# Four early groups of pairs among the last tables, the copy of turned matches moved to VectorE, and one identity sum per tile moved to GpSimd

### Which function is being tuned?

```python
def _L1_conv_ref(local_feat, ...):          # feat: (n = 1024 pixels, 256)
    A = einsum(norm, W, norm).reshape(b, n, t, nd)
    top_A = jnp.argmax(A, axis=-1)           # one match per pixel and row
    top_feat = local_feat[b, t, top_A]       # (n, 32 rows, 256)
    y = conv(top_feat, conv_w, 'VALID', groups=c) + conv_b   # 7 taps, 26 rows out
    ln = (y - mu) * lax.rsqrt(var + LN_EPS) * ln_gamma + ln_beta
    act = jnp.where(ln >= 0, ln, NEG_SLOPE * ln)
    return mean(act, axis=1)
x = x + _L0_conv_ref(_gn(x), ...)
x = x + _L1_conv_ref(_gn(x), ...)
```

### What does the change do?

Four groups of pairs (`EARLY_GROUPS`) are put into the order after tables 17, 19, 21 and 23, so their pairs 0 to 7 use banks 0 to 3; tables from 16 on go to two banks, 4 and 7, instead of four, and the ring of GpSimd's parts has four places for tables 8 to 25. All stages of the matches of tile 1 now lie among the tables. The copy of turned matches of tiles 2 to 7 is done by VectorE, after its part of the same group, and no longer by ScalarE. Of each tile one pair and not two is summed by TensorE, and GpSimd adds the other.

```diff
--- before.py
+++ after.py
@@ -46,6 +46,9 @@
 
 TOK_BANK, SMALL_BANK = 4, 7
 Y_BANKS, NEAR_BANK = 5, 5
+EARLY_GROUPS = {17: 0, 19: 1, 21: 2, 23: 3}
+EARLY_PAIRS = 2 * len(EARLY_GROUPS)
+MIXING = min(EARLY_GROUPS) - 1
 
 ALL_PAIRS = TILES * PAIRS
 GROUPS = ALL_PAIRS // 2
@@ -58,10 +61,29 @@
 NEAR_STAGES = {"sim0": 0, "sim1": 1, "turn": 3, "count": 4}
 NEAR_BEFORE = 9
 
-NEAR_FIRST = {7: (0, "sim0"), 9: (0, "sim1"), 11: (0, "turn"), 13: (0, "count"), 19: (1, "sim0"), 22: (1, "sim1")}
-NEAR_SECOND = {0: "turn", 2: "count"}
+NEAR_FIRST = {7: (0, "sim0"), 9: (0, "sim1"), 11: (0, "turn"), 13: (0, "count"), 18: (1, "sim0"), 20: (1, "sim1"), 22: (1, "turn"), 24: (1, "count")}
 KEYS_AFTER = [3, 4, 5, 6]
 LOWER_FROM = [5, 8]
+
+
+def pair_bank(g):
+
+    return g % 4 if g < EARLY_PAIRS else (g - EARLY_PAIRS - 1) % Y_BANKS
+
+
+def table_bank(n):
+
+    return TABLE_BANKS[n % 4] if n < MIXING else [4, 7][n % 2]
+
+
+def g_place(n):
+
+    return n if n < EARLY_PAIRS else EARLY_PAIRS + n % 4
+
+
+def last_before(place, n):
+
+    return max((m for m in range(n) if place(m) == place(n)), default=None)
 
 
 def near_start(tile):
@@ -87,7 +109,7 @@
 PRELU_LAG = 2
 NEG_SLOPE = 0.01
 LAST_PAIRS = 3
-PE_SUMS = [3, 7]
+PE_SUMS = [5]
 CLOCK_AT_END = {2: 3, 3: 2}
 
 
@@ -122,10 +144,10 @@
             items.append(("keys", KEYS_AFTER.index(n)))
         if n in NEAR_FIRST:
             items.append(("near", *NEAR_FIRST[n]))
-    for p in range(GROUPS + SUM_LAG + 2):
+        if n in EARLY_GROUPS:
+            items.append(("group", EARLY_GROUPS[n]))
+    for p in range(len(EARLY_GROUPS), GROUPS + SUM_LAG + 2):
         items.append(("group", p))
-        if p in NEAR_SECOND:
-            items.append(("near", 1, NEAR_SECOND[p]))
         for tile in range(2, TILES):
             items.extend(("near", tile, stage) for stage, n in NEAR_STAGES.items() if p == near_start(tile) + n)
     return items
@@ -293,7 +315,6 @@
         junk = sb("junk", [P, 8, C], F16)
 
         g_ring = z_ring[:].rearrange("p s u n -> p (s u) n")
-        GR = 2 * ZR
         acc = sb("acc", [P, 2, 2 * C])
         total = sb("total", [P, 2, C])
         out_sb = sb("out_sb", [P, 2, C])
@@ -369,9 +390,6 @@
 
         def load_block(k):
             return x_pix[:, k, :], d["x"][:, k * STRIDE:(k + 1) * STRIDE, :]
-
-        def pair_bank(g):
-            return g % Y_BANKS
 
         def sum_of(tile):
 
@@ -790,19 +808,20 @@
             def table(n):
 
                 i, q = divmod(n, 4)
-                bank = ps[:, TABLE_BANKS[n % 4], :]
-                if n >= 4:
-
-                    if summed_on_pe(n - 4):
-                        pe.wait_ge(S["f_lo_ready"], n - 3)
+                bank = ps[:, table_bank(n), :]
+                before = last_before(table_bank, n)
+                if before is not None:
+
+                    if summed_on_pe(before):
+                        pe.wait_ge(S["f_lo_ready"], before + 1)
                     else:
-                        pe.wait_ge(S["g_summed"], on_vector(n - 4))
+                        pe.wait_ge(S["g_summed"], on_vector(before))
                 rng = slice(q * TERMS, (q + 1) * TERMS)
                 ins = mm(bank, of_tile(i, q), row_terms[rng, :], start=True, stop=not summed_on_pe(n))
                 if summed_on_pe(n):
 
                     pe.wait_ge(S["g_ready"], n + 1)
-                    ins = mm(bank, ident[:], g_ring[:, n % GR, :], start=False, stop=True)
+                    ins = mm(bank, ident[:], g_ring[:, g_place(n), :], start=False, stop=True)
                 ins.then_inc(S["table_ready"], 1)
 
             def keys(n):
@@ -849,11 +868,12 @@
                     pe.wait_ge(ot_mixed[u], (tile // 2 + 1) * 2 * 16)
                 if tile == 0:
                     pe.wait_ge(S["f_lo_ready"], 2 * a + 2)
-                if g in TABLE_BANKS:
-                    pe.wait_ge(S["f_lo_ready"], F_TABLES)
-                if g >= Y_BANKS:
-
-                    pe.wait_ge(S["z_even" if g % 2 else "z_odd"], (g - Y_BANKS) // 2 + 1)
+                before = last_before(pair_bank, g)
+                if before is not None:
+
+                    pe.wait_ge(S["z_odd" if before % 2 else "z_even"], before // 2 + 1)
+                elif pair_bank(g) in TABLE_BANKS:
+                    pe.wait_ge(S["f_lo_ready"], max(n for n in range(F_TABLES) if table_bank(n) == pair_bank(g)) + 1)
                 y = ps[:, pair_bank(g), :]
                 first = ot[:, u, a // 2 if a % 2 == 0 else a // 2 + 1, :]
                 second = ot[:, u, a // 2 + 1, :] if a % 2 == 0 else ot_mix[:, u, a // 2, :]
@@ -1123,15 +1143,15 @@
 
             def low(n):
                 dve.wait_ge(S["f_hi_ready"], n + 1)
-                src = ps[:, TABLE_BANKS[n % 4], :] if summed_on_pe(n) else g_ring[:, n % GR, :]
+                src = ps[:, table_bank(n), :] if summed_on_pe(n) else g_ring[:, g_place(n), :]
                 V.tensor_tensor(f_lo[:, n // 2, n % 2, :], src, f_hi[:, n // 2, n % 2, :], ALU.subtract).then_inc(S["f_lo_ready"], 1)
 
             def table(n):
                 if not summed_on_pe(n):
                     dve.wait_ge(S["g_ready"], n + 1)
                     dve.wait_ge(S["table_ready"], n + 1)
-                    g = g_ring[:, n % GR, :]
-                    V.tensor_tensor(g, g, ps[:, TABLE_BANKS[n % 4], :], ALU.add).then_inc(S["g_summed"], 1)
+                    g = g_ring[:, g_place(n), :]
+                    V.tensor_tensor(g, g, ps[:, table_bank(n), :], ALU.add).then_inc(S["g_summed"], 1)
                 for k in ([n - 1] if n else []) + ([n] if n == F_TABLES - 1 else []):
                     low(k)
 
@@ -1147,6 +1167,9 @@
 
                         dve.wait_ge(S["et_ready"], tile)
                     V.tensor_tensor(eq[:, at], sim, a_max[:, n].unsqueeze(2).broadcast_to([P, ROWS // 2, COLS]), ALU.is_equal).then_inc(S["a_eq"], 1)
+                elif stage == "turn" and tile >= 2:
+                    dve.wait_ge(S["et_ready"], tile + 1)
+                    V.tensor_copy(eq_t[:].rearrange("p t n -> p (t n)"), ps[:, NEAR_BANK, :].bitcast(F16)).then_inc(S["et_copied"], 1)
                 elif stage == "count":
 
                     for n in range(2):
@@ -1348,10 +1371,10 @@
             def table(n):
                 if summed_on_pe(n):
                     act.wait_ge(S["table_ready"], n + 1)
-                    src = ps[:, TABLE_BANKS[n % 4], :]
+                    src = ps[:, table_bank(n), :]
                 else:
                     act.wait_ge(S["g_summed"], on_vector(n))
-                    src = g_ring[:, n % GR, :]
+                    src = g_ring[:, g_place(n), :]
                 A(f_hi[:, n // 2, n % 2, :], src, ACT.Copy).then_inc(S["f_hi_ready"], 1)
                 if n == 0:
                     act.wait_ge(S["nrm_inverse"], 1)
@@ -1360,7 +1383,7 @@
                     scale_keys(1)
 
             def near(tile, stage):
-                if stage == "turn":
+                if stage == "turn" and tile < 2:
                     act.wait_ge(S["et_ready"], tile + 1)
                     A(eq_t[:].rearrange("p t n -> p (t n)"), ps[:, NEAR_BANK, :].bitcast(F16), ACT.Copy).then_inc(S["et_copied"], 1)
 
@@ -1510,15 +1533,16 @@
                     pool.wait_ge(S["f_mixed_first"], 2 * 16)
                 if n == 11:
                     pool.wait_ge(S["f_mixed_rest"], 2 * 16)
-                if n >= GR:
-                    pool.wait_ge(S["f_lo_ready"], n - GR + 1)
+                before = last_before(g_place, n)
+                if before is not None:
+                    pool.wait_ge(S["f_lo_ready"], before + 1)
                 if a % 2 == 0:
                     src, pat = feat[:, a // 2 + ch, :], ch
                 elif ch == 0:
                     src, pat = feat[:, a // 2 + 1, :], 2
                 else:
                     src, pat = f_mixed[:, a // 2, :], 3
-                g = g_ring[:, n % GR, :].rearrange("p (o c) -> p o c", o=2)
+                g = g_ring[:, g_place(n), :].rearrange("p (o c) -> p o c", o=2)
                 G.tensor_tensor(g, w_taps[:, 2 * pat:2 * pat + 2, :], src.unsqueeze(1).broadcast_to([P, 2, C]), ALU.mult).then_inc(S["g_ready"], 1)
 
             def add(g):
```

### Where does the old version spend its time?

One profiled execution on the slowest core, in us unless ns is written; L12 is line 12 of the kernel. 1 busy time (PEld: TensorE's weight loads), 2 busy tenths in 40 slices (PEclk: granted clock), 3 DMA queues, 4 the chain that ended last, 5 costly groups with the idle time before them and its releaser, 6 DMA issues.

```text
span 346.8 us, 7289 instructions; the slowest of 8 cores (345.7 to 346.8 us)
## 1 busy us (share of the span) xinstructions
PE 314.8 (91%) x2578; PEld 181.3 (52%) x2578; DVE 271.9 (78%) x628; ACT 263.2 (76%) x777; POOL 243.5 (70%) x266
## 2 busy tenths in 40 slices
PE   4998899999999989799999989998999999997864
PEld 3794566666666648694333434444444444353333
DVE  2687896978779655849999789797989888988774
ACT  1247796868668664068644699999999999999992
POOL 6351896658545475949999127878887878787985
PEclk9999999999999999789999999999999999999998
DMA  5451040522304012020000000001000010000000
GB/s 135 140 113 43 4 47 3 89 47 44 58 1 61 3 32 62 0 60 31 2 1 23 0 11 15 16 20 28 15 2 23 16 26 15 24 17 24 15 2 31
DMA packets 9577, 11.25 MB, mean 32 GB/s; under 512 B 1594, under 2 KB 7748, under 8 KB 9540
## 3 DMA queue, kind: packets, MB, share of 16 engines
q1 hardware_dynamic: 8448, 10.17, 13.5%
q10 hardware_dynamic: 1092, 0.61, 0.7%
HBM read 3.69 MB, written 1.06 MB: 14 GB/s over the span
## 4 chain that ended last, share of the span: by engine, by line
PE 46%; ACT 26%; DVE 18%; DMA 4%; issue 3%; POOL 2%; SPq 1%; DVEq 0%
ACT junk L1372 13%; ACT z_ring L1384 8%; PE ps L805 6%; PE ps L490 4%; PE ps L682 4%; PE ps L492 4%; PE ps L491 4%; DVE z_ring L1185 3%; PE ps L618 2%; PE ps L666 2%; PE ps L638 2%; PE ps L801 2%; DMA x_pix<-in_x 2%; PE ps L652 2%; DVE mx L999 2%
## 5 line engine op out<-in xcount | busy, mean ns | idle before, releaser
L1532 POOL TENSOR_TENSOR acc<-z_ring,acc 128x512 f32<-128x512 f32 x69 | 87.9, 1275 | 23.0 <-ACT z_ring L1384 16.6
L1185 DVE SCALAR_TENSOR_TENSOR z_ring<-ps,ssq,rows_bc 128x256 f32<-128x256 f32 x208 | 86.3, 478 | 1.8
L1372 ACT ACTIVATE junk<-ps 128x256 f16<-128x256 f32 x208 | 80.9, 462 | 1.0 <-PE ps L863 0.7
L1384 ACT ACTIVATE z_ring<-z_ring 128x1024 f32<-128x1024 f32 x51 | 58.6, 1155 | 0.0
L1372 ACT ACTIVATION_READ_ACCUMULATOR junk<-ps 128x1 f32 x208 | 57.1, 287 | 0.0
L1465 POOL TENSOR_TENSOR big<-big,rz 128x512 f32<-128x512 f32 (+1 forms) x25 | 25.7, 1026 | 33.0 <-DVE rz L1014 32.6
L860 PE MATMUL ps<-big,ot 128*128 128x512 f16 x104 | 39.5, 380 | 7.1 <-DVE z_ring L1185 7.1
L861 PE MATMUL ps<-big,ot 128*128 128x512 f16 x104 | 39.4, 379 | 0.0
L1268 ACT ACTIVATE big<-ps 64x512 f32<-64x512 f32 x49 | 28.8, 587 | 3.4 <-PE ps L652 3.1
L1522 POOL TENSOR_TENSOR z_ring<-w_taps,feat 128x512 f32<-128x512 f32 x20 | 27.1, 1377 | 5.1 <-ACT feat L1311 5.1
L999 DVE TENSOR_REDUCE mx<-ps 128x8 f32<-128x512 f32 (+1 forms) x25 | 16.8, 671 | 15.7 <-PE ps L618 15.7
(11 more groups left out here) (207 smaller groups left out, 795.5 us busy)
## 6 DMA issues: line engine op xcount, KB each, us to landing
z_ring<-z_ring SPq DMA_DIRECT2D x6, 256.0 KB, 4.1
ot_mix<-ot SPq DMA_DIRECT2D x16, 96.0 KB, 2.1
out<-out_sb SPq DMA_DIRECT2D x8, 128.0 KB, 2.1
feat<-in_w_qkv SPq DMA_DIRECT2D x1, 768.0 KB, 8.7
res_even<-z_ring SPq DMA_DIRECT2D x3, 256.0 KB, 4.0
w_taps<-taps_apart SPq DMA_DIRECT2D x12, 64.0 KB, 3.3
res_odd<-z_ring SPq DMA_DIRECT2D x3, 256.0 KB, 3.9
x_pix<-in_x SPq DMA_DIRECT2D x4, 128.0 KB, 5.4
```

Of the source, the lines that this page charges most:

```text
L1185: last = V.scalar_tensor_tensor(z_ring[:, slot, u, at], ps[:, pair_bank(2 * p + u), at], ssq[:, slot, 2, n:n + 1], rows_bc[:, 0, :], ALU.m ...
L1372: last = A(junk[:, g % 4 * 2 + o, :], ps[:, pair_bank(g), o * C:(o + 1) * C], ACT.Square, accum_out=ssq[:, g // 2 % ZR, 0, n:n + 1])
L1384: A(z, z, ACT.Prelu, alpha=NEG_SLOPE).then_inc(S["l_ready"], 1)
L1532: G.tensor_tensor(acc[:, u, :], *terms, ALU.add).then_inc(S["l_added"], 1)
```

### How fast was the old version?

| | us |
| --- | --- |
| median of 3 runs | 349.01 (348.55 to 349.83) |
| the profiled execution | 348.62 |
| its span on the slowest core | 346.8 |
| spans of all cores | 345.7 to 346.8 |
| granted clock of TensorE, mean of each core | 0.986 to 1.000 |

### Did it help?

Change in run time: +6.3%.

| | before | after |
| --- | --- | --- |
| median | 348.78 us (348.44 to 349.83) | 371.22 us (370.80 to 371.48) |
| span on the slowest core of the profiled run | 346.8 us | 369.7 us |
| spans of all cores | 345.7 to 346.8 us | 364.7 to 369.7 us |
| mean granted clock of the cores | 0.986 to 1.000 | 0.972 to 0.987 |

The medians are of four executions each. The change makes the kernel 22.4 us slower: ratio 1.0634, 95% interval 1.0610 to 1.0657. The forecast was 355 us with a range up to 360.

A forecast was written before the change was run, and what follows sets the result against it. ScalarE was taken to set the pace among the groups, and TensorE to be full among the last tables. 349.0 + 0 + 6 (the 6 for the copy) gave 355 us, range 346 to 360.

The forecast's parts named there:

- TensorE's work is only moved: Early groups among the last tables: 6.9 us of pairs added, group 4 starting at 205 to 208 us; 0, give or take 2.
- The copy: Tiles 2 to 7, copy on VectorE: later count and pair outweigh ScalarE's saved 0.91 us; about 6.5 us slower, or 4.5.
- The sum given to GpSimd: Each tile: adds 1.3 us to GpSimd, which has 3 us idle, and frees 0.9 us of TensorE; 0.
- The strongest way to the other side: Among groups, late count not felt: ScalarE's 5.5 us come off, up to 2 from early groups; about 342 us; faster 0.19.

### Why was the prediction wrong?

**The main cause.** The early groups among the last tables cost 13.1 us when they were put in alone (361.5 against 348.4 us), and 9.5 of these come from the tables' having two banks of PSUM instead of four: with four banks for the tables and the same early groups (whose pairs then had two banks instead of four) the kernel took 352.0 us. The 9.5 us are waits of TensorE for its banks and the falls of its clock that came with them. The copy moved to VectorE alone cost 5.7 us, the sum given to GpSimd alone 2.0. The three add up to 20.8 of the 22.4 us.

**The step that failed: "TensorE's work is only moved", 0 give or take 2.** Measured alone, this term was 13.1 us. The prediction added up busy time in the stretch and took it that the tables would get longer by TensorE's 6.9 us of pairs and ScalarE's early work would pay for that. It did not follow who frees a bank. With two banks the matmul of table n must wait until the table in the same bank two before it is split into halves; and every engine walks one list, so VectorE's low half of that table stands behind the normalising of the early group, which stands behind ScalarE's squares and root of it, which stand behind TensorE's pairs. TensorE, ScalarE and VectorE thus worked in turn. One round of it in the timeline after (start us, us, engine, line; in brackets the idle time before):

```profile
202.02 0.38 PE L883 MATMUL ps<-big,ot_mix 128*128 128x512 f16 x1
...
204.11 0.29 ACT L1416 ACTIVATE ssq<-ssq,cols 128x4 f32<-128x4 f32 x1
...
204.65 1.66 DVE L1208 SCALAR_TENSOR_TENSOR z_ring<-ps,ssq,rows_bc 128x256 f32<-128x256 f32 x4
...
206.22 0.68 DVE L1147 TENSOR_TENSOR big<-ps,big 128x512 f16<-128x512 f32 x1
...
206.96 0.38 PE L820 MATMUL ps<-row_terms,terms 32*128 32x512 f16 x1 [2.23 <-DVE big L1147]
```

The last matmul of an early group (202.02) is followed by ScalarE's root, VectorE's normalising and only then the low half that frees the bank for table 23, whose matmul starts at 206.96. At the end of the stretch the same happens once more: the first pair of group 4 takes the bank of the last but one table, whose low half VectorE reaches behind group 3's normalising and the product of tile 1's matches (L1178, which the change put there too), and the pair starts after 4.10 us of idling.

```profile
213.21 1.29 DVE L1147 TENSOR_TENSOR big<-z_ring,big 128x512 f16<-128x512 f32 x1
214.43 1.28 DVE L1178 SCALAR_TENSOR_TENSOR ot<-ps,eq_t 128x512 f16<-128x512 f32 x2
215.63 1.27 DVE L1147 TENSOR_TENSOR big<-ps,big 128x512 f16<-128x512 f32 x2
...
216.45 0.38 PE L880 MATMUL ps<-big,ot 128*128 128x512 f16 x1 [4.10 <-DVE big L1147]
```

Two banks make TensorE wait even without a group between. The first such wait, 1.45 us before the matmul of table 16 at 182.49, came before any early group: VectorE writes the low half of table 14 only in its turn for table 15, behind another addition.

```profile
181.14 0.69 DVE L1154 TENSOR_TENSOR z_ring<-z_ring,ps 128x512 f32<-128x512 f32 x1
181.75 0.68 DVE L1147 TENSOR_TENSOR big<-ps,big 128x512 f16<-128x512 f32 x1
```

Group 4's square root ended at 221.8 us instead of 208.7. The prediction had group 4 start at 205 to 208 us; its squares started at 218.1 (before: 205.9).

**What the prediction left out: the clock.** With the waits for banks TensorE's clock fell too. Around 182 us, after an idle time of 1.45 us, the steps of fp32 and fp16 matmuls in the trace double, from 0.22 to 0.43 us for one of 512 columns in fp16; that is 1.2 instead of 2.4 GHz. On the slowest core the granted clock was 0.57 from 182 to 190 us.

```profile
182.49 0.56 PE L820 MATMUL ps<-row_terms,terms 32*128 32x512 f16 x1 [1.45 <-DVE big L1147]
...
182.00:190.00 8.00, 7.51 (x14) 2.29 (x14) 1.90 (x3) 2.35 (x7) 4.91 (x4) 0.57 0.07 16
```

With the early groups alone, two cores that kept the full clock at this place ended at 354.5 and 355.2 us and the other six at 357.7 to 358.8. On one of these two the same 1.45 us of idling stood before the same matmul (at 181.49 us), and the clock did not fall; so that wait alone does not decide it. Both lost the clock later, between 204 and 208 us (granted 0.57 and 0.61), and the other six a second time between 212 and 220 us. The 3 us are thus what two falls cost more than one, and the clock's whole share of the 13 us stays open. The Trainium skill has a page, "TensorE: Matmul & The Clock Gate", whose section "A second HAM failure mode: psum-queue depth-cycling" says that a kernel that cycles through banks with short idle times between its matmuls can swing between the half and the full clock. The trace agrees so far as the swing goes: the granted clock is 0.57 here and back at 1.00 from 200 to 210 us, and it stays at 1.00 on all eight cores from 180 to 210 us when the tables have four banks and TensorE no longer idles before them for VectorE.

**What remains with four banks, 3.6 us.** The prediction had this part right in kind, but its size is outside the 2 us that were allowed: TensorE is nearly full there (26.5 of 30 us), so the early pairs push out the tables' end, and ScalarE's early work brings group 4 no further forward. Its square root ended at 210.3 us, 1.6 later than before, and group 5's 3.2 later. In this kernel TensorE also waited 0.49, 1.14 and 0.42 us for the normalising of an early group, as the early pairs had two banks, and 0.87 us for the product of tile 1's matches. What share each of these has was not measured; no run took the 3.6 us apart.

**The copy: the mechanism was right and the sum near.** The prediction said that the count waits for the copy, which comes behind VectorE's normalising, so that the next pair and ScalarE's squares are late by more than the 0.91 us that ScalarE is spared: 6.5 us with a copy of 1 us, 4.5 with one of 0.6. Measured alone: 5.7 us. The copy took 0.68 us, less than ScalarE's 1.02. One wording in it is off: ScalarE does not wait 1.2 us more and give back 0.91, which would leave 0.3; the 1.2 us is what is left when both are counted (it was then taken six times as 1.1). With the copy at its measured 0.68 us, 1.2 becomes 0.9 and the sum 5.5 us. Measured, ScalarE's waits for pairs rose by 9.8 us over six tiles, 1.6 each, and a tile got longer by 0.95 us. After the change, around one of them:

```profile
272.30 0.68 DVE L1172 COPY eq_t<-ps 128x1024 f16<-128x1024 f16 x1
...
273.04 0.60 PE L860 MATMUL ps<-eq_t,earlier 128*128 128x512 f16 x2 [1.81 <-DVE eq_t L1172]
273.48 0.38 PE L880 MATMUL ps<-big,ot 128*128 128x512 f16 x1
...
274.55 0.38 ACT L1395 ACTIVATE junk<-ps 128x256 f16<-128x256 f32 x1 [1.31 <-PE ps L883]
```

TensorE waits 1.81 us for the copy, and ScalarE 1.31 us for the pair behind it. That this is a matter of place was shown by putting the count one group later: where the next tile's similarities left room, the loss at the copy went; where they did not, they waited 2.4 us for the product of the matches instead. That kernel took 352.9 us instead of 354.2. On the copy's speed the Trainium skill, page "VectorE: DVE Perf Modes", section "The perf-mode tier table", says that a plain copy out of PSUM runs at up to two elements a cycle while two-tensor operations from there run at one. The trace agrees: 1024 elements in 0.68 us, as long as the subtraction of 512 (0.68 us).

**The sum given to GpSimd: 0 was forecast, 2.0 us measured.** Over seven tiles it was 0 (348.8 us with the last tile left as before). The prediction weighed GpSimd's idle time in the middle of the kernel and did not look at the end, where nothing runs behind the last additions: GpSimd's last additions and its fold ended 5.6 us behind the last square root instead of 3.7, and VectorE's last sum had to wait for them, where it had waited for TensorE before.

**The strongest way to the other side**, that TensorE stays far enough ahead to hide the late count, did not come: in all six tiles the count waited for the copy.

**Partly open: 1.6 us** between the sum of the parts and the whole. In the whole change the step between two square roots with the first of the six copies took 5.9 us on the slowest core, with the copy alone 4.3, and TensorE's clock is at the half level in it (granted 0.72 from 232 to 236 us). Seven of the eight cores of that run had this fall and a step of 5.8 to 6.0 us; the eighth, at 1.00 from 228 to 238 us, had 4.3, as with the copy alone, where the clock did not fall there. So this step is longer by the clock. But from group 4's root to group 51's the whole is only some 0.9 us above its parts (8.1 against 5.8 for the copy and 1.4 for the early groups), so the rest lies ahead of group 4 and was not traced; why the clock falls a further time when both are together was not tried either.

### What carries over to other kernels?

When work is pulled into a stretch where engines hand buffers round, don't sum their busy times only: for each buffer that gets fewer places, write down who frees it and what stands before that in the freeing engine's own order; here half the banks cost 9.5 us, part of it through a lower clock. An operation moved to an engine with idle time is as late as the work ahead of it there, so look at what waits for its result and whether that has other work in front of it. And a change that is free in the middle of a pipeline (a sum given to GpSimd) must be priced again in the last tile.

### What did the runs show of the hardware?

- On the slowest core a wait of TensorE of 1.45 us was followed by a stretch at the half clock (granted 0.57 from 182 to 190 us), where the same matmuls took 0.43 us a step instead of 0.22. With the early groups alone the fall hit six of eight cores at that place; the other two had theirs some 20 us later. It makes a stretch look full in the profile (8.00 busy of 8.00 us, with 16 matmuls, against 6.90 with 23).
- Among the groups of pairs one such fall made the step between two square roots 1.5 to 1.7 us longer: 5.8 to 6.0 us against 4.3 between the cores of the whole change, and 6.7 to 6.9 against 5.2 between the cores of the kernel with the copy on VectorE and the count one group later.
- VectorE's copy of 128x1024 fp16 from PSUM took 0.68 us, ScalarE's of the same data 1.02 us.
